# A selective scan with two state buffers, the multiplication by C one scan later, one-pass selection matmuls and residual sums on TensorE

**Profile.** The page is one execution under the profiler, slowest core; times in us unless marked ns, Lnnn a source line. Parts: engine busy times, 40 slices in busy tenths (PEclk is TensorE's granted clock), DMA queues, the critical chain, the costliest instruction groups (busy, mean ns, idle before and its releaser), DMA issues.

```text
span 608.5 us, 5732 instructions
## 1 busy us (share of the span) xinstructions
PE 425.8 (70%) x1477; PEld 172.9 (28%) x1477; DVE 534.5 (88%) x582; ACT 355.9 (58%) x594; POOL 398.3 (65%) x176
## 2 busy tenths in 40 slices
PE   4898586786598595887598695887597694467353
PEld 3332121322232241323232241322242241113142
DVE  4779997989998998989998999989998999999822
ACT  2675874496547675496547775497537774443221
POOL 5588597567776777576776688566776688575000
PEclk9988886997988987987988787987988787777756
DMA  8084044300660044400560043400660044400000
GB/s 213 2 180 98 0 89 95 93 1 1 137 152 5 1 99 80 114 0 0 138 151 4 0 97 93 103 0 0 138 155 0 0 99 92 103 1 0 17 1 18
DMA packets 27360, 39.11 MB, mean 64 GB/s; under 512 B 3816, under 2 KB 10056, under 8 KB 27344
## 3 DMA queue, kind: packets, MB, share of 16 engines
q1 hardware_dynamic: 25424, 38.51, 28.0%
q10 hardware_dynamic: 1920, 0.42, 0.4%
HBM read 3.27 MB, written 2.10 MB: 9 GB/s over the span
## 4 chain that ended last, share of the span: by engine, by line
DVE 37%; issue 22%; POOL 16%; PE 10%; ACT 7%; SPq 4%; DMA 3%; DVEq 1%; POOLq 0%; ACTq 0%
DVE state L904 19%; POOL prod L742 11%; DVE weighted L913 9%; SPq L326 4%; DMA du_rep<-z_wm 2%; PE dense_ps L449 2%; DVE g L920 1%; POOL rs L762 1%; ACT decay_ps L554 1%; DVE g_act L955 1%; PE dense_ps L447 1%; PE y_ps L427 1%; ACT L578 1%; ACT x L565 1%; DVE g_act L951 1%
## 5 line engine op out<-in xcount | busy, mean ns | idle before, releaser
L904 DVE TENSOR_TENSOR_SCAN state<-decay_ps,prod 128x512 f32<-128x512 f32 x256 | 299.2, 1208 | 32.1 <-ACT decay_ps L554 16.7
L742 POOL TENSOR_TENSOR prod<-du_rep,b_rep 128x2048 f32<-128x2048 f32 x63 | 284.8, 4530 | 41.5 <-DVE state L904 35.7
L554 ACT ACTIVATE decay_ps<-delta_rep,a_neg 128x512 f32<-128x512 f32 x252 | 169.8, 687 | 74.6 <-DVE state L904 74.2
L913 DVE TENSOR_TENSOR weighted<-state,c_ps 128x2048 f32<-128x2048 f32 x64 | 146.4, 2287 | 2.7 <-DVE state L904 0.6
L416 PE MATMUL c_ps<-xd,pick 96*128 96x512 f32 x128 | 84.4, 747 | 86.3 <-DVE weighted L913 86.3
L427 PE MATMUL y_ps<-weighted,gather 128*32 128x512 f32 x512 | 87.2, 760 | 6.4 <-DVE weighted L913 6.4
L762 POOL TENSOR_TENSOR rs<-ve,powm 128x4 f32<-128x4 f32 x16 | 16.2, 1012 | 104.5 <-ACT nm L560 104.5
L447 PE MATMUL dense_ps<-h_t,tap_t 128*128 128x512 f32 x128 | 58.9, 604 | 6.5 <-ACT h_t L599 6.5
L416 PEld LDWEIGHTS c_ps<-xd,pick 96*128 96x128 f32 x128 | 25.0, 222 | 120.0 <-DVE weighted L913 111.9
L559 ACT ACTIVATE ve<-mv 128x4 f32<-128x4 f32 x16 | 3.3, 206 | 71.4 <-DVE mv L939 44.1
L746 POOL TENSOR_TENSOR z_wm<-z_e,z_wm 128x512 f32<-128x512 f32 x15 | 18.7, 1269 | 30.3 <-ACT z_wm L622 25.3
(11 more groups left out here) (125 smaller groups left out, 550.0 us busy)
## 6 DMA issues: line engine op xcount, KB each, us to landing
du_rep<-z_wm SPq DMA_DIRECT2D x64, 256.0 KB, 5.0
delta_rep<-z_ln SPq DMA_DIRECT2D x64, 256.0 KB, 4.8
out_dram<-y_out SPq DMA_DIRECT2D x8, 256.0 KB, 4.6
state<-L_attn_in_proj_w_in ACTq DMA_DIRECT2D x1, 256.0 KB, 4.1
x_all<-L_attn_x_in SPq DMA_DIRECT2D x1, 256.0 KB, 4.5
weighted<-L_ffn_w_gate_in SPq DMA_DIRECT2D x1, 192.0 KB, 10.7
weighted<-L_ffn_w_up_in SPq DMA_DIRECT2D x1, 192.0 KB, 4.3
weighted<-L_ffn_w_down_in SPq DMA_DIRECT2D x1, 192.0 KB, 5.1
```

What stands on the lines that cost most here:

```text
L554: A(decay_ps[n % DECAYS][:, :], decay_ps[n % DECAYS][:, :] if spread_first else delta_rep[:, h, c, :], ACT.Exp, scale=a_neg[:, col:col + 1 ...
L742: TT(prod[quad % 2][:, :, :], du_rep[:, h, :, :], b, ALU.mult).then_inc(prod_ready, 1)
L904: dve.tensor_tensor_scan(state[:, n % BLOCKS, :], decay_ps[n % DECAYS][:, :], prod[n // BLOCKS % 2][:, n % BLOCKS, :], 0.0, ALU.mult, ALU. ...
L913: TT(weighted[quad % 2][:, :, :], state[:, :, :], c_ps[:, :].unsqueeze(1).broadcast_to([P, BLOCKS, T]), ALU.mult).then_inc(weighted_ready, 1)
```

**Old kernel.**

- time, median of 3 runs: 611.58 us (610.78 to 611.78)
- the profiled execution, its span: 610.23 us, 608.5 us
- VectorE (DVE) busy: 534.5 us (88%)
- TensorE (PE) busy: 425.8 us (70%), granted clock 0.838 of full speed
- GpSimd (POOL) busy: 398.3 us (65%)
- ScalarE (ACT) busy: 355.9 us (58%)

**Task.**

```python
h = x * rsqrt(mean(x * x, -1) + 1e-5) * norm_w
xs, res = split(h @ in_proj_w.T, 2)
u = silu(causal_conv4(xs) + conv_b)
delta, Bm, Cm = split(u @ x_proj_w.T, [64, 80])
delta = softplus(delta @ dt_proj_w.T + dt_proj_b)
# for each of 256 channels d and 16 states n, over the 512 steps:
state = exp(delta * A) * state + (delta * u) * Bm
y = sum over n of state * Cm
out = ((y + u * D) * silu(res)) @ out_proj_w.T + x
x1 = layernorm(x + out)
ff = (silu(x1 @ wg.T) * (x1 @ wu.T)) @ wd.T
result = layernorm(x1 + ff)
```

**Patch.**

- `state` becomes two buffers. The multiplication of quad q by C is issued behind the first scan of quad q+1 (the last quad's behind the first scan of the next batch).
- x_proj's result is copied as `xd` (float32) and as `bc`, rounded to f32r with its rounding error beside it in further rows; `pick`, now f32r, selects and adds both in one pass.
- The residual sums x + out (as 2x) and x1 + ff become matmuls with 2I and I that add into the same PSUM bank. ScalarE copies the sums out. x1 is copied once as float32, in place of a high and a low f32r part; the gate and up matmuls read that.
- eps and the minus of the norms' shift move from ScalarE to GpSimd; the second norm's application and the store of the output come one batch later.
- The jobs get new places: `PLAN`, the banks and the tables `ACT_AT`, `DVE_AT` and `POOL_AT`. GpSimd computes the next batch's first products ahead of the second norm.

```diff
+        pick = sb("pick", [P, 2 * CHUNKS, P], f32r)
+        xd = sb("xd", [P, T])
+        bc = pair("bc", [P, T], f32r)
-        state = sb("state", [P, BLOCKS, T])
+        state = pair("state", [P, BLOCKS, T])
...
-        PLAN = [["C", "S", "h", "xs0", "proj"],
-                ["C", "S", "xs1", "res0"],
-                ["C", "res1", "S", "xd"],
-                ["C", "S", "z0", "z1", "x1"],
-                ["C", "S", "gate0", "up0", "gate1", "up1", "gate2"],
-                ["C", "S", "up2", "b0", "b1"],
-                ["C", "S", "down0", "down1", "b2", "b3"],
+        PLAN = [["h", "C", "S", "xs0", "res0", "proj"],
+                ["C", "S"],
+                ["xs1", "res1", "C", "xd", "S"],
+                ["z0", "S", "C", "x1"],
+                ["z1", "S", "C", "gate0", "up0", "gate1"],
+                ["up1", "gate2", "up2", "C", "S", "b0", "b1"],
+                ["C", "b2", "b3", "down", "S"],
                 ["C", "S"]]
...
+        ACT_AT = {"hx": 0, "y": 9, "h": 1, "r1": 7, "silu": 11, "xd": 13, "x1n": 13, "z": (15, 16), "x1": 16,
+                  "ze": 16, "zw": 17, "zwm": 18, "ln": 20, "gate": (19, 21, 24), "b": (24, 24, 29, 29), "down": 29}
+        DVE_AT = {"combine": (22, 3), "stats1": 9, "gate": (20, 21, 23), "up": (21, 23, 24), "stats2": 29}
+        POOL_AT = {1: [], 2: [], 3: ["norm1"], 4: [], 5: ["low", "error0", "error1", "soften0"], 6: ["scale0"],
+                   7: ["soften1"], 8: ["scale1", "norm2"]}
...
-                mm(c_ps[:, :], pick[:, CHUNKS + quad % CHUNKS, :], xd[it.now][:, :], start=True, stop=True
+                mm(c_ps[:, :], pick[R:, CHUNKS + quad % CHUNKS, :], bc[it.now][R:, :], start=True, stop=True
...
+                    if n == (1 if it.k0 == -1 else 0):
+                        it.wait(pe, low_ready, 1, 1, 1)
+                    last = mm(ps[:, :], pick[R:, n, :], bc[it.next][R:, :], start=True, stop=True)
...
+                            mm(ps[:, i * P:(i + 1) * P], g[:, h, i * P:(i + 1) * P], out_t[:, h, :],
+                               start=(h == 0), stop=False)
...
+                        last = mm(ps[:, i * P:(i + 1) * P], twice[:, :], xk, start=False, stop=True)
...
-                    mm(ps[:, :], w, x1_hi[:, :], start=True, stop=False)
-                    last = mm(ps[:, :], w, x1_lo[:, :], start=False, stop=True)
+                    last = mm(ps[:, :], (gate_t if kind == "gate" else up_t)[:, n, :], x1_t[:, :], start=True, stop=True)
...
+                        last = mm(ps[:, i * P:(i + 1) * P], ident[:, :], x1[:, i, :], start=False, stop=True)
...
+            def take_xd(it):
+                it.wait_full(act, "xd")
+                it.wait(act, low_ready, 1, 0, 1)
+                A(xd[:, :], it.ps("xd")[:, :], ACT.Copy).then_inc(xd_ready, 1)
+                it.take(A(bc[it.next][R:, :], it.ps("xd")[R:, :], ACT.Copy), "xd")
...
+                act.wait_ge(consts0, 7)
+                A(pick[:, :, :], pick0, ACT.Copy).then_inc(pick_ready, 1)
...
+            sel(out=pick0, in_=pick0, compare_op=ALU.not_equal, fill=1.0, base=-XC,
+                pattern=[[-NL, 2 * CHUNKS], [0, DB], [-1, NL]], channel_multiplier=1).then_inc(consts0, 1)
...
+            def low(it, quad=0):
...
+                TT(bc[it.next][XC:, :], xd[XC:, :], bc[it.next][XC:, :].bitcast(f32), ALU.subtract).then_inc(low_ready, 1)
...
-                it.wait(dve, weighted_ready, QUADS, 0, n // BLOCKS)
+                if n % BLOCKS == 0:
+                    it.wait(dve, weighted_ready, QUADS, 0, n // BLOCKS - 1)
...
-                        if n % BLOCKS == BLOCKS - 1:
-                            weigh(it, n // BLOCKS)
+                        if n % BLOCKS == 0 and n > 0:
+                            weigh(it, n // BLOCKS - 1)
+                        elif n == 0 and it.outs:
+                            weigh(it, QUADS - 1, -1)
```

More of the change, by code:

```diff
@@ L46, in mamba_swiglu_postln @@
     DECAYS = 3
+    DENSE = 6 - DECAYS
     ctx = ExitStack()
@@ L119, in room @@
             return cut
-        cut = room(state[:, :, :])
+        cut = room(state[0][:, :, :])
         in_raw = cut(P, 2 * HALVES * M).rearrange("p (c m) -> p c m", m=M)
@@ L158, in mamba_swiglu_postln @@
         y_ps = pb("y_ps")
-        dense_ps = [pb(f"dense_ps{i}") for i in range(3)]
+        dense_ps = [pb(f"dense_ps{i}") for i in range(DENSE)]
         ld_x0 = sem("ld_x0")
@@ L187, in mamba_swiglu_postln @@
         hx_ready = sem("hx_ready")
-        full = [sem(f"full{i}") for i in range(3)]
-        taken = [sem(f"taken{i}") for i in range(3)]
+        full = [sem(f"full{i}") for i in range(DENSE)]
+        taken = [sem(f"taken{i}") for i in range(DENSE)]
+        xd_ready = sem("xd_ready")
+        low_ready = sem("low_ready")
         z_step = sem("z_step")
@@ L262, in __init__ @@
                 earlier = [n for k in range(-1, k0) for n in jobs_of(k)]
-                self.before = [sum(BANK[n] == b for n in earlier) for b in range(3)]
+                self.before = [sum(BANK[n] == b for n in earlier) for b in range(DENSE)]
             def count(self, each, batch, n):
@@ L296, in run @@
         def run(eng, iteration):
-            for k in (-1, 0):
+            for k in (-1, 0, 1, 2):
                 iteration(Iteration(k))
-            with eng.Fori(0, (B - 2) // 2) as i:
-                for k in (1, 2):
+            with eng.Fori(0, (B - 4) // 2) as i:
+                for k in (3, 4):
                     iteration(Iteration(k, 2 * i))
@@ L334, in iteration @@
                     halves = [value(it.count(HALVES, 1, h + 1)) for h in range(HALVES)]
-                if it.outs:
-                    done, row = value(it.count(1, -1, 1)), value((it.k0 - 1 + it.ahead) * T)
+                if it.done:
+                    done, row = value(it.count(1, -2, 1)), value((it.k0 - 2 + it.ahead) * T)
+                if it.done:
+                    rows = y_rows[row:row + T, :] if isinstance(row, int) else y_rows[bass.ds(row, T), :]
+                    sp.wait_ge(y_ready, done)
+                    sp.dma_start(rows.rearrange("(i t) m -> t i m", t=P), y_out[it.now][:, :, :]
+                                 ).then_inc(y_free[it.now], 16)
                 if it.ins:
@@ L355, in iteration @@
                         replicate(du_rep, du, 1, c, du_in)
[L356 to L360, removed]
             run(sp, iteration)
+            sp.wait_ge(y_ready, B)
+            sp.dma_start(y_rows[(B - 1) * T:, :].rearrange("(i t) m -> t i m", t=P), y_out[(B - 1) % 2][:, :, :]
+                         ).then_inc(y_free[(B - 1) % 2], 16)
             for s in y_free:
@@ L604, in dense @@
                                 silu(it, name, dst, h)
[L605 to L612, removed]
+                    if step == at["xd"]:
+                        take_xd(it)
+                    for h in range(HALVES):
+                        if step == at["z"][h]:
+                            if h == 0:
+                                it.wait(act, delta_ready, HALVES, 0, HALVES)
+                            z_parts(it, h)
+                    if step == at["ze"]:
                         it.wait(act, z_step, 4, 1, 2)
@@ L639, in dense @@
+                if it.ins and step == at["ln"]:
+                    it.wait(act, z_step, 4, 1, 3)
+                    A(z_ln[:, :, :], z_e[:, :, :], ACT.Ln, bias=1.0).then_inc(ln_ready, 1)
+                if it.outs:
+                    for b in range(HID):
+                        if step == at["gate"][b]:
                             it.wait_full(act, f"gate{b}")
+                            if b == 2:
+                                it.wait_taken(act, "gate0")
                             A(g_th[:, b % 2, :], it.ps(f"gate{b}")[:, :], ACT.Tanh, scale=WSCALE / 2
@@ L641, in dense @@
                               ).then_inc(g_th_ready, 1)
-                    if step == 29:
-                        shift_scale(it, mv2, mv2_ready, ve2, nm2, ve2_ready)
-                    if step == 31:
-                        act.wait_ge(y_free[it.next], 16 + 16 * ((it.k0 - 1) // 2) + 8 * it.ahead)
-                        normalise(it, y_out[it.next], r2, rs2, nmr2, shift2_ready, y_ready)
+                if it.ins:
+                    for q in range(CHUNKS):
+                        if step == at["b"][q]:
+                            take_b(it, q)
@@ L648, in head @@
+                if it.outs and step == at["down"]:
+                    act.wait_ge(y_free[it.next], 16 + 16 * ((it.k0 - 1) // 2) + 8 * it.ahead)
+                    it.wait_full(act, "down")
+                    it.take(A(y_out[it.next][:, :, :], it.ps("down")[:, :].rearrange("p (i m) -> p i m", m=M),
+                              ACT.Copy), "down")
             def head(it):
@@ L689, in iteration @@
                         exp_decay(it, n + 1)
-                    if it.k0 == 0 and n == 0:
+                    if it.k0 == 0 and n == 1:
                         late_copies()
@@ L720, in _ @@
```

(93 more changed lines are left out.)

189 lines of the change are left out of this document (91 added, 98 removed).

**Effect.** Run time went down by 3.4%.

The kernel takes 589.68 us (median of 4 runs, 589.46 to 591.55) beside 611.18 us of the kernel before: ratio 0.9661, 95% interval 0.963 to 0.9692. The profiled execution took 589.53 us, its span is 587.8 us. VectorE is busy in 514.7 us of it (88%), TensorE in 420.6 (72%, granted clock 0.812), GpSimd in 418.9 (71%), ScalarE in 368.8 (63%).

The account below looks back on a forecast made before the run. VectorE was taken to set the pace: 2.1 + 0.5 + 0.8 + 1.0 = 4.4 us for each of about 7.5 batches, 33 us, less 2 us lost at the start, takes 611.6 to 580 us, range 569 to 594.

Parts of the forecast that it names:

- Work removed from VectorE: Steady batch on VectorE: both residual sums and the low part of x1 leave, about 2.1 us a batch gained.
- The deferral: Between scans and multiplications by C: with two state buffers 0.4 to 0.6 us of drain a batch goes.
- GpSimd's products ahead of the second norm: VectorE's 0.9 us wait ahead of scans: norm 2 moves behind quad 0's product, 0.8 us a batch gained.
- The step that failed: VectorE's 2.3 us wait for exponentials: ScalarE's silu block stops waiting 1.1 us for the second gate, 1.0 us gained.
- the sum: All steady gains: 4.4 us for each of about 7.5 batches, 33 us, less 2 us at the start.
- the way to a slower kernel: Added ScalarE work and jobs ahead of C delay exponentials or c over 5 us a batch: about 620 us; slower 0.07.
- the main case: Whole kernel: 4.4 us a batch gained and 2 us lost at the start, 580 us; chance of faster 0.90.
- The start: Ahead of the first b: split selection, its extra constant and one more wait lose some 2 us.

**Why the prediction came out as it did.**

The prediction was 580 us, faster, for 589.68 measured. That VectorE sets the pace and that work taken off it shortens the batch was right, but of the 31.6 us forecast a third did not come.

**The main cause.** VectorE bounds the kernel, and the change took work off it: of a steady batch's 68.1 us, VectorE's time outside waits went from 64.3 to 61.0 us, which is 3.3 of the 3.5 us that the batch got shorter, while its waits stayed at 3.8 and 3.6 us. The largest single part is shown by a run: with both residual sums put back on VectorE, at the place where ScalarE now copies them, the kernel took 601.75 us, 12 us (by the intervals 9 to 15) of the 21.5 us gained. In a steady batch 1.1 us of that are VectorE's own time and some 0.8 us longer waits, for exponentials and for c. With each quad's multiplication by C moved back behind its own last scan, and nothing else changed, the kernel took 594.23 us, so the deferral is worth some 3 us (0.4 to 6); with every selection matmul issued twice it took 593.32 us, some 4 us (1 to 7). All of it hangs on the new order on TensorE: with the matmul for c and the sums over the states put first in each list again, and nothing else changed, the kernel took 710.39 us, and the deferral alone in the kernel before took 672.07 us.

**Work removed from VectorE: 2.1 us a batch forecast, right.** The residual sums and x1's low part took 2.1 us start to start, and all three are gone. The removal of x1's low part (0.6 us a batch) wasn't undone by itself.

**The deferral: 0.5 us a batch forecast, about right, in part by luck.** The forecast was the drain between scans and multiplications. The trace shows more than that gone: 0.9 us of gaps outside waits and 0.6 us of listed waits. Undone alone the deferral costs 0.7 us a batch (65.3 for 64.6), the balance of effects that the forecast did not hold: without it VectorE's time outside waits is 0.5 us longer and it waits 1.9 us for c where it waited 0.5, but only 1.1 us for exponentials where it waited 2.3.

**GpSimd's products ahead of the second norm: 0.8 us forecast, right by the trace** (0.9 us of wait in the batch before, none after). This part wasn't undone by itself.

**The step that failed: 1.0 us a batch fewer waits for exponentials, because ScalarE's silus no longer wait for the second gate.** That wait did go, 1.10 to 0.15 us, and yet VectorE's wait for exponentials stayed at 2.3 us a batch. ScalarE's whole block was the limit: four silus, their two table loads of 1.28 us and, new in one step, two copies and a normalisation of 2.8 us between two exponentials. The prediction had named the loads and the copies, and took off only 0.1 us for them. With tanh in place of silu, which leaves out the two loads and keeps the copies and the normalisation, the kernel took 575.85 us and the wait fell to some 0.6 us a batch. No run moved the copies, so how much their new place adds stays open. The Trainium skill ("ScalarE: Activation LUTs", What ACT_TABLE_LOAD costs) gives about 1283 ns for a load; the trace agrees, 1.28 us each. The drain of about 1380 ns that the same section adds for every switch isn't seen here: the load behind the silus ends at 255.49 us and the next exponential starts at 255.51.

**Not in the sum: 1.3 us a batch of new waits.** The prediction named late c and late exponentials as the way to a slower kernel, and priced them in the main case at nothing. VectorE waits 0.5 us for c, which stands behind the projection in TensorE's list, and 0.8 us for a gate's tanh, because the logarithm with its two table loads now stands just ahead of it. With the logarithm replaced by a copy as well, that wait was gone in the steady batches and the kernel took 572.23 us.

**The start: 2 us lost forecast, 2.9 measured; the end: nothing forecast, 2.1 us lost.** The start was put down to the split of the selection, its extra constant and one more wait; by the timelines all of it comes in at the extra constant, beside which one VectorE operation took 3.53 us (last section). At the end, from the first to the last gate operation of the last batch, VectorE takes 575.65 - 569.30 = 6.4 us, and took 595.86 - 591.28 = 4.6, which is 1.8 of the 2.1 us. Behind 5.6 us without work TensorE runs its first matmuls there at a granted clock of 0.50 (1.2 GHz) in both kernels, and one float32 gate or up matmul takes 1.8 us start to start, where the two f32r passes took 0.85. This is read from the traces alone. The first batch gained 1.5 us, not 4.4: VectorE waits 7.0 us for GpSimd's products up to the second batch's first scan, 3.9 before.

So the sum was 7.5 x 4.4 - 2 = 31 us, and the measured spans give six steady batches at 3.7, 3.5 us from the first and last batch together, less 5.0 us at the ends: 20.7 us.

**What to carry to other kernels.**

An operation that is issued later must also move back in the list of every in-order engine that waits for it: in the kernel before the deferral alone, with its matmul first in TensorE's lists, cost 61 us. In the kernel after, with that matmul first, it cost 66 us (644.14 us without the deferral, where two small VectorE steps moved too, and 710.39 with it); with the matmul behind the other jobs it gained a few (594.23 without, 589.68 with). When work leaves the bounding engine, price what then limits it: here ScalarE's table loads, of which the two round the silus held some 13 us and all four of a batch some 17 us. An experiment that puts work back must put it where the buffer it frees comes free as early as before; of the 20 us lost with both sums put back two steps late, 8 us were the place and not the work.

**What the runs showed of the hardware.**

In the kernel before with the deferral alone, TensorE stood idle for 6.28 us, and the matmul that it had waited for ran at half the full clock, so it was late twice over. The busy times by stretch (from and to, length, each engine's busy time with instructions, granted clock, DMA share, GB/s):

```profile
262.60:264.60 2.00, 1.97 (x2) 0.50 (x2) 2.00 (x2) 0.00 (x0) 2.00 (x1) 0.50 0.93 154
275.60:276.60 1.00, 1.00 (x6) 0.52 (x5) 0.60 (x1) 0.00 (x0) 0.00 (x0) 1.00 0.00 0
```

The matmul for c took 2.08 us at the granted clock of 0.50 (1.2 GHz) and 1.02 us at 1.00 (2.4 GHz), where TensorE had been busy just before.

At the start of the kernel after, one small VectorE operation took 3.53 us while its seven neighbours took 0.28 us in the median. The timeline of all engines and VectorE's own there:

```profile
8.14 3.01 POOL L752 TENSOR_SCALAR_AFFINE_SELECT delta_rep<-delta_rep 128x1024 f32<-128x1024 f32 x1
...
11.10 0.53 POOL L754 MEMSET spread<- 128x512 f32 x1
```

```profile
8.18 3.53 DVE L881 TENSOR_SCALAR delta_rep<-state,cw 128x128 f32<-128x128 f32 x1
```

It starts just behind GpSimd's added selection and ends at 11.71, just behind the memset that follows it (11.63). In the kernel before, without that selection, the longest of the eight took 0.63 us and ended at 8.82, again 0.08 us behind the same memset (8.74). That is the 2.9 us by which the first scan is later: TensorE's transposes behind these operations start at 12.73 (9.85 before), the first scan at 38.66 (35.76). The Trainium skill ("SBUF — State Buffer", Who interferes with whom) says that VectorE in a 2-port mode and GpSimd share one pair of ports, and that whichever issues first holds it for the whole instruction while the other is fully blocked; the times agree with that for this operation, but no trace shows that it ran in such a mode, and no run here moved the selection to prove it.
